# VectorE's normalised row moved right behind the first maxima, GpSimd's value copy moved between the root and the split

### What does this kernel compute?

```python
def reference(x, ctx_1024, ...):
    x = x + _L0_attn_ref(_layernorm(x), Wq, Wk, Wv)                 # rotary self attention
    x = x + _L0_xattn_ref(_layernorm(x), ctx_1024, ctx_1024, ...)   # cross attention, biases
    x = x + _L0_ffn_ref(_layernorm(x), router_w, expert_weights)    # top 2 of 8 experts
    return x

def _layernorm(x, axis=-1, eps=1e-05):
    m = jnp.mean(x, axis=axis, keepdims=True)
    v = jnp.var(x, axis=axis, keepdims=True)
    return (x - m) / jnp.sqrt(v + eps)
```

### What was edited?

VectorE's `normalise(r)` for row t - 4 is moved up, from behind `rsum` and `att` to right behind the first maxima. GpSimd's copy into `vpad` was the first thing of step t, for unit t; it is now made in step t for unit t + 1, behind the root (and behind GpSimd's own row, where it has one) and ahead of the split. Nothing is computed differently and no instruction is added or removed.

```diff
@@ VectorE, step(t)
                 if live(t + AHEAD):
                     maxima(t + AHEAD, 0)
+                r = row_unit(t, 4)
+                if r is not None and r not in POOL_ROWS:
+                    normalise(r)
                 u = t - 2
                 if live(u):
...
                     nc.vector.tensor_tensor(att[u % 2][:, :, :], heads[:, :, 0:D],
                                             rsum[u % 2][:, :].unsqueeze(2).broadcast_to([128, H, D]), ALU.mult).then_inc(att_done, 1)
-                r = row_unit(t, 4)
-                if r is not None and r not in POOL_ROWS:
-                    normalise(r)
                 for work in MID.get(t, ()):
                     extra(*work)
@@ GpSimd
+            def pad_values(u):
+
+                ph, b = unit(u)
+                if b % GB == 0:
+                    if ph == SELF:
+                        read_values(pool, b // GB)
+                    else:
+                        read_pair(pool, "context_v", b // GB)
+                need(pool, pv, u - 1)
+                values = (vself if ph == SELF else context)[:, b, :].rearrange("m (j s d) -> m j s d", s=2, d=D)
+                nc.gpsimd.tensor_copy(vpad[u % 2][:, :, :].rearrange("m j (s e) -> m j s e", s=2)[:, :, :, 0:D],
+                                      values).then_inc(vpad_done, 1)
+
             def step(t):
-                if live(t):
-                    ph, b = unit(t)
...
-                    nc.gpsimd.tensor_copy(vpad[t % 2][:, :, :].rearrange("m j (s e) -> m j s e", s=2)[:, :, :, 0:D],
-                                          values).then_inc(vpad_done, 1)
                 if crossing(t):
...
                     row_root(r)
                     if r in POOL_ROWS:
                         normalise(r)
+                if live(t + 1):
+                    pad_values(t + 1)
                 for work in MID.get(t, ()) + LATE.get(t, ()):
                     if work[0] in ("add", "split_a", "split_b", "expert"):
                         extra(*work)
```

More of the change, by code:

```diff
@@ L1212, in extra @@
                     nc.gpsimd.tensor_tensor(hid[:, g, :], acc[g % 2][:, :], one[g % 2][:, :], ALU.add).then_inc(f_result, 1)
-            def step(t):
-                if live(t):
-                    ph, b = unit(t)
[L1217 to L1223, removed]
-                    nc.gpsimd.tensor_copy(vpad[t % 2][:, :, :].rearrange("m j (s e) -> m j s e", s=2)[:, :, :, 0:D],
-                                          values).then_inc(vpad_done, 1)
+            def pad_values(u):
[9 more added lines that the diff above has]
+                                      values).then_inc(vpad_done, 1)
+            def step(t):
                 if crossing(t):
```

### Where does the old version spend its time?

One profiled execution on the slowest core, in us unless ns is written; L12 is line 12 of the kernel. 1 busy time (PEld: TensorE's weight loads), 2 busy tenths in 40 slices (PEclk: granted clock), 3 DMA queues, 4 the chain that ended last, 5 costly groups with the idle time before them and its releaser, 6 DMA issues.

```text
span 229.3 us, 7006 instructions
## 1 busy us (share of the span) xinstructions
PE 185.8 (81%) x2504; PEld 119.0 (52%) x2504; DVE 185.7 (81%) x419; ACT 129.4 (56%) x281; POOL 164.5 (72%) x342
## 2 busy tenths in 40 slices
PE   7685886759989787877977878899998899976890
PEld 2352444536757555655646646577676646441330
DVE  6799649945799989989998998997986886868872
ACT  2205111446777766767776767676776855550762
POOL 7578594975688788878879876776667456870795
PEclk9998899967999999999999999999997999988999
DMA  5663641145423513517425315230000000000011
GB/s 147 175 183 95 184 108 47 35 112 137 123 64 106 139 49 98 142 30 197 111 52 139 97 48 143 55 92 4 4 7 1 3 1 26 23 23 23 18 32 47
DMA packets 23080, 17.86 MB, mean 78 GB/s; under 512 B 3485, under 2 KB 22534, under 8 KB 23046
## 3 DMA queue, kind: packets, MB, share of 16 engines
q1 hardware_dynamic: 22518, 17.15, 28.4%
q10 hardware_dynamic: 528, 0.26, 0.4%
HBM read 3.41 MB, written 1.05 MB: 19 GB/s over the span
## 4 chain that ended last, share of the span: by engine, by line
DVE 37%; PE 29%; issue 14%; POOL 8%; ACT 4%; DMA 2%; SPq 2%; DVEq 0%; POOLq 0%; ACTq 0%
DVE smax L1026 21%; PE ps_pair L538 6%; PE ps_both L600 5%; PE ps_x L634 4%; PE ps_pair L579 3%; PE ps_both L577 3%; DVE rsum L1060 3%; POOL two L1207 2%; DVE xh L901 2%; DVE xh L980 2%; DMA hid<-in_x 2%; POOL one L1209 2%; PE ps_pair L618 2%; SPq L377 2%; POOL hid L1212 1%
## 5 line engine op out<-in xcount | busy, mean ns | idle before, releaser
L1026 DVE TENSOR_REDUCE smax<-ps_both 128x8 f32<-128x1024 f32 x61 | 74.4, 1220 | 14.9 <-PE ps_both L600 13.3
L820 ACT ACTIVATE probs<-ps_pair 128x1024 f32<-128x1024 f32 x64 | 65.5, 1023 | 32.5 <-PE ps_pair L618 32.3
L600 PE MATMUL ps_both<-kst,qst 62*128 62x128 bf16 x488 | 24.9, 221 | 19.1 <-DVE smax L1026 16.3
L634 PE MATMUL ps_x<-probs,vpad 128*32 128x128 f32 x1024 | 36.3, 285 | 0.0
L600 PEld LDWEIGHTS ps_both<-kst,qst 62*128 62x128 bf16 x488 | 15.3, 95 | 34.5 <-DVE smax L1026 24.9
L634 PEld LDWEIGHTS ps_x<-probs,vpad 128*32 128x32 f32 x1024 | 27.3, 113 | 4.2 <-issue 1.0
L618 PE MATMUL ps_pair<-qst,kst 64*128 64x128 bf16 x512 | 26.2, 220 | 1.7 <-ACT probs L820 1.0
L1243 POOL CAST shift<-smax 128x16 bf16<-128x16 f32 x32 | 6.3, 198 | 26.5 <-DVE smax L1026 23.4
L901 DVE TENSOR_SCALAR xh<-hid,moments,rstd 128x128 f32<-128x128 f32 x23 | 20.4, 888 | 1.0 <-POOL rstd L1136 1.0
L538 PE MATMUL ps_pair<-xt,wt 128*128 128x512 f32 x32 | 16.5, 664 | 5.4 <-ACT xt L734 5.4
L1136 POOL TENSOR_TENSOR rstd<-rvar,minus_half 128x1 f32<-128x1 f32 x32 | 18.4, 574 | 2.7
(11 more groups left out here) (143 smaller groups left out, 371.4 us busy)
## 6 DMA issues: line engine op xcount, KB each, us to landing
kst<-part SPq DMA_DIRECT2D x48, 128.0 KB, 2.6
qst<-part SPq DMA_DIRECT2D x48, 128.0 KB, 2.5
qst<-shift_t SPq DMA_DIRECT2D x64, 4.0 KB
out<-hid SPq DMA_DIRECT2D x8, 128.0 KB, 1.8
hid<-in_x SPq DMA_DIRECT2D x1, 768.0 KB, 6.3
experts_s<-in_L_ffn_expert_weights SPq DMA_DIRECT2D x1, 512.0 KB, 4.0
hid<-in_x ACTq DMA_DIRECT2D x1, 256.0 KB, 3.9
constants_s<-in_constants SPq DMA_DIRECT2D x1, 192.0 KB, 3.3
```

The source lines that it names most:

```text
L600: ins = pe.matmul(banks[a][:, N * p:N * p + N], qst[rows, ring, GB * half + p, cols], kst[rows, ring, GB * half + p, cols], start=True, st ...
L634: last = pe.matmul(ps_x[32 * j:32 * j + 32, N * a:N * a + N], vpad[u % 2][:, 4 * a + j, 32 * s:32 * s + 32], probs[u % 2][:, j // 2, a, (2 ...
L820: nc.scalar.activation(probs[u % 2][:, half, :, :, :].rearrange("m a p n -> m (a p n)"), ps[:, :, :].rearrange("m k n -> m (k n)"), ACT.Ex ...
L1026: nc.vector.tensor_reduce(smax[u % 2][:, :, GB * half:GB * half + GB], ps_both[:, :, :].rearrange("n a (p m) -> n a p m", p=GB), AX.X, ALU ...
```

### How long did it take before?

| | before |
|---|---|
| median of 3 runs | 232.66 us (231.36 to 233.48) |
| profiled execution, its own time / its span | 231.3 / 229.3 us |
| busy share: TensorE, VectorE, ScalarE, GpSimd | 81%, 81%, 56%, 72% |
| 63.0 to 107.3 us of the span: VectorE, TensorE, GpSimd busy | 40.92, 36.15, 35.58 us of 44.31 |
| `xh` of VectorE (L901) on the page | 23 rows, 20.4 us, mean 888 ns |
| second maxima of two neighbouring steps begin at | 78.87 and 83.30 us |
| scores of the second half between them, TensorE | 82.17 us, 0.40 us long |
| first maxima of two neighbouring steps, no `xh` between them | 59.10 and 62.99 us |

### Did it help?

The edit saved 4.0% of the run time.

| | before | after |
|---|---|---|
| median (4 runs each, side by side) | 232.77 us | 222.80 us |
| ratio after to before, 95% interval | | 0.960 (0.955 to 0.965) |
| profiled execution, its own time / span | 231.3 / 229.3 us | 221.44 / 219.4 us |
| busy share TensorE, VectorE, ScalarE, GpSimd | 81, 81, 56, 72% | 84, 80, 59, 75% |
| chain that ended last, share of VectorE / TensorE | 37 / 29% | 24 / 46% |

What follows compares the result with a forecast made beforehand. VectorE was taken to set the pace in steps 4 to 22, about 4.43 us each; 19 steps saving 0.35 to 0.4 us, about 7 us, less about 1 us given back, made 226.4 us, range 222.8 to 229.8.

Steps and rivals of the forecast that it cites:

- The row waits for GpSimd, and is not a microsecond of work: VectorE's normalised row, steps 4 to 22: 0.34 us at best, 1.01 us as a rule, waiting until GpSimd's running operation ends.
- The row meets the cast and is held by it: Row moved forward about 0.40 us on VectorE: meets GpSimd's cast, ending near 82.34, not the subtraction; if held, ends at 82.42.
- A step gets shorter by 0.4 us if the cast holds the row: VectorE, steps 4 to 22: second maxima start near 82.9 instead of 83.30, 0.4 us saved; 0.5 us if not held.
- Give-back of 1 us in heavy and crossing steps: Two crossing steps, where GpSimd has both residual adds, and TensorE's heavier steps give back about 1 us.
- GpSimd's copy as part of the gain: GpSimd's copy only changes place, loses nothing in the loop, and delays cast and subtraction by its 0.29 us.
- The way to slower, the row losing to the subtraction: VectorE's row waits for the delayed subtraction: 0.8 us more in each of 19 steps, about 247 us; slower by over 1%: 0.05.
- The tail is worth nothing: At the end the row delays att by 0.34 us in two steps where TensorE mostly leads: about nothing.

### Why the direction was right and the size was only just inside the range

The main cause of the gain: VectorE's normalised row, 0.34 us of work, had been waiting for GpSimd's 1.16 us subtraction in each of 19 steps, and now meets the end of the shorter cast instead. Its median fell from 1.01 to 0.48 us, and the 19 steps together from 85.22 to 76.79 us: 8.43 us of the 9.9 us by which the two profiled spans differ. Two runs show that it is this wait: with the old order and the split's operations cut to 8 columns the row took 0.34 us in its old place and the kernel 222.6 us, and with only the copy moved, which delays the subtraction, the row's median rose to 1.24 us and the kernel took 237.0 us.

Point by point:

- **The row waits for GpSimd, and is not a microsecond of work.** Right. Before, it ended 0.08 us behind the subtraction (83.38 against 83.30); after, it ends 0.07 us behind the cast (80.32 against 80.25). The Trainium skill ("SBUF — State Buffer", section "Who interferes with whom") tells of a port pair shared by VectorE and GpSimd, which `tensor_scalar` on VectorE can take in its two-port mode; whoever has it holds off the other engine for the whole instruction. That the wait is one for this pair fits all runs, but no run here tried another form of the row.
- **The row meets the cast and is held by it.** Right for the full change: 0.48 us instead of 0.34.
- **A step gets shorter by 0.4 us if the cast holds the row.** Too small, and this is the step of the forecast that failed in size: it measured 0.53 us (first to second maxima 2.03 instead of 2.56 us). The forecast added durations end to end, but in these rows one instruction begins before the recorded end of the one ahead. GpSimd's copy of 0.29 us pushed the cast back by only 0.24 us (79.40 to 79.64), which gives 0.05 us. From the row's end to the second maxima it took 0.41 us, not 0.45: `rsum` began at 80.25 with the row ending at 80.32. The rest is rounding. (The row itself began at 79.84, with the maxima ending at 79.93, but that gave nothing, as the cast held it.)
- **Give-back of 1 us in heavy and crossing steps.** Near, a little low: 19 x 0.53 = 10.1 us, and 8.43 came, so 1.6 us were given back. Two steps gave nothing, 1.1 us of it: there VectorE waited 0.55 and 0.57 us for TensorE's second scores (second maxima at 104.76 and 129.73), behind TensorE's extra work for the offset and the cross queries. The two crossing steps, where GpSimd has both residual adds and so starts the cast late, gave 0.28 us each, 0.5 us less together: the row began almost with the cast and took 0.62 and 0.73 us.

```profile
104.76 1.23 DVE L1026 TENSOR_REDUCE smax<-ps_both 128x8 f32<-128x1024 f32 x1 [0.55 <-PE ps_both L600]
...
115.63 0.61 POOL L1185 CAST part<-full 128x512 bf16<-128x512 f32 x1
115.69 0.62 DVE L901 TENSOR_SCALAR xh<-hid,moments,rstd 128x128 f32<-128x128 f32 x1
...
119.73 0.73 DVE L901 TENSOR_SCALAR xh<-hid,moments,rstd 128x128 f32<-128x128 f32 x1
119.78 0.61 POOL L1193 CAST part<-rest 128x512 bf16<-128x512 f32 x1
...
129.73 1.23 DVE L1026 TENSOR_REDUCE smax<-ps_both 128x8 f32<-128x1024 f32 x1 [0.57 <-PE ps_both L600]
```

- **GpSimd's copy as part of the gain.** The forecast used it to place the cast and did not ask what it was worth. It is worth nothing: with the row alone moved the kernel took 222.8 us, and the 19 steps 75.87 us, 0.92 us less than with both. Without the copy ahead of it the cast is nearly over when the row comes, and the row takes 0.34 us.
- **The way to slower, the row losing to the subtraction.** It did not happen with the full change, but the mechanism is real: it is what the copy alone does, 237.0 us. The 0.8 us per step named for it stood for a row that waits ahead of sums and att, at a later subtraction; with the row behind them the wait grew by 0.24 us.
- **The tail is worth nothing.** Right as to the change. The 1.5 us by which the two profiled executions differ there is TensorE's granted clock. In the kernel before it fell to half speed (1.2 GHz) between 174 and 178 us, where the granted clock averages 0.57 of the full 2.4 GHz, after 4 us in which TensorE was busy for 3.35 us; the weighting of one unit took 1.94 us there instead of 1.08. A second profiled execution of the changed kernel lost 2.4 us in the same stretch of the program against the first. What sets off these falls stays open; their place moved from run to run. Over their whole spans the seven executions of the kernel before that ran beside the experiments had a mean granted clock of 0.944, eight of the changed kernel 0.957, so the change may have a part in them; no run tells.

So 226.4 us was forecast and 222.8 measured. The 19 steps gave 8.43 us where the forecast had about 7 less 1 us, because each step was put 0.13 us too low; the other 1.5 us between the two profiled executions is TensorE's clock behind the steps, which the forecast did not have. (The terms as written, 232.66 - 7 + 1, make 226.7 us rather than 226.4; with 0.4 us a step they make 226.1.) That the median stands on the lower edge of the range of 222.8 to 229.8 us and not outside it is luck: two of its four runs took less, 221.44 and 221.86 us, and the same kernel measured 223.4 us in four others.

### What carries over to other kernels?

When an instruction on VectorE has two very different durations for one shape, look at what GpSimd has under way, and whether both end together: the long one is then a wait. Here the wait was cured by moving one of the two so that the short instruction arrived when a shorter operation of GpSimd was ending; half of a change that shifts the long one later can make it worse, so each half is to be timed alone. Savings along one engine are to be read from start to start of neighbouring rows, not by adding durations.

### What did the runs show of the hardware?

- Beginning first by a hair does not win. The row began 0.01 us before the subtraction and waited it out (83.11 and 83.12, with only the copy moved); in a crossing step of the changed kernel it began 0.05 us before the cast (119.73 and 119.78) and took 0.73 us. With 0.14 us of lead (84.36 and 84.50, with only the row moved) it went through in 0.34 us. The Trainium skill ("SBUF — State Buffer", section "Who interferes with whom") says that whoever issues first gets the pair for the whole instruction; by recorded starts this did not hold at 0.01 us.
- By recorded times, GpSimd's hold ends before its operation does. A row that began 0.17 us before the recorded end of the cast took 0.34 us, as long as one that meets nothing; one that waits from earlier ends only 0.07 to 0.08 us behind that end.
- The waiting falls almost wholly on VectorE here. From the start of GpSimd's cast to the start of its subtraction it was 0.69 to 0.70 us with a row waiting between them and without. Where the row had the lead of 0.14 us it ran beside the subtraction's first 0.20 us by the records, and the subtraction took 1.21 us instead of 1.16.
